# Graph attention: the end of each layer's edge loop rearranged, with shorter last softmax pieces and two quads of sums a slot

## The diff under test

Pieces: twelve of four turns, then one of three turns and one of one. From slot 180 of a layer (HASTE) two quads are summed in a slot where their weights are there; the pieces that end at slots 192 and 204 do two stages of their softmax a slot. In these late quads (from quad 152 on) the bank is zeroed first by a matmul of zeros, and each tile's product is accumulated at its own offset from the quad's first node, so that VectorE adds all 512 columns of the bank at once; in slots 180 to 207 it does so ahead of the slot's picks. The table of slots gives no sums in slots 192 to 196, 205 to 208 and 215; its last sums are in slot 217, where before they were in slot 235. Who makes the late one-hots changes too: ScalarE always two; VectorE two and GpSimd none for sums up to slot 207, then GpSimd two and VectorE none, and one each in the last turn. The offsets are worked out once, before the first attention layer.

```diff
-PIECES = TURNS // PIECE_TURNS
+WHOLE_PIECES = 12
+PIECE_LENGTHS = (PIECE_TURNS,) * WHOLE_PIECES + (3, 1)
+PIECES = len(PIECE_LENGTHS)
+PIECE_AT = [sum(PIECE_LENGTHS[:c]) for c in range(PIECES)]
 PT = PIECE_TURNS * SLOTS
 LAG = PIECE_TURNS + 3
+LAG_QUADS = LAG * QUADS
+ALL_QUADS = TURNS * QUADS
+HASTE = 180
+LATE = HASTE - LAG_QUADS
+LATE_QUADS = ALL_QUADS - LATE
...
+        def dve_quad_places(then, settled):
+
+            late_start = start[:, LATE * QUAD:].rearrange("p (q k) -> p q k", k=QUAD)
+            then(dve.tensor_scalar(quad_at[:], late_start[:, :, 0], float(NW - QUAD * P), None, ALU.min))
+            settled()
+            then(dve.tensor_tensor(tile_in_quad[:].rearrange("p (q k) -> p q k", k=QUAD), late_start,
+                                   quad_at[:].unsqueeze(2).to_broadcast([P, LATE_QUADS, QUAD]), ALU.subtract))
+            dve.memset(zero[:], 0.0)
+
...
+                    whole_edges = WHOLE_PIECES * PT * P
+                    sp.dma_start(order[k][:, 0:WHOLE_PIECES * P].rearrange("t (c p) -> t c p", p=P),
+                                 a["dst_line"][k:k + whole_edges].rearrange("(c t p) -> t c p", t=PT, p=P)).then_inc(order_in.sem, 16)
+                    for c in range(WHOLE_PIECES, PIECES):
+                        first, n = PIECE_AT[c] * SLOTS * P, PIECE_LENGTHS[c] * SLOTS
...
+        STAGES = len(DVE_LINKS) - 1
+        HOP_OF_STAGE = {0: 0, 1: 1, 2: 2, 4: 3, 5: 4, 6: 5}
+        HASTY_PIECE = WHOLE_PIECES - 1
+
+        def first_quad(c):
...
+
+        def stage_slot(c, k):
+
+            return end_quad(c) + (k // 2 if HASTY_PIECE <= c < PIECES - 1 else k)
+
+        def weights_slot(c):
+            return stage_slot(c, STAGES - 1) + 1
+
+        def sums_by_slot():
+
+            found, q, n = {}, 0, LAG_QUADS
+            while q < ALL_QUADS:
+                most = 1 if n < HASTE else 2
+                found[n] = []
+                while len(found[n]) < most and q < ALL_QUADS and weights_slot(piece_of(q)) + (piece_of(q) >= HASTY_PIECE) <= n:
+                    found[n].append(q)
+                    q += 1
+                n += 1
+            return found
+
+        SUMS = sums_by_slot()
+        SUM_SLOT = {q: n for n, quads in SUMS.items() for q in quads}
+        ALL_SLOTS = max(SUMS) + 1
+        RESCALED = {c: weights_slot(c) if c >= HASTY_PIECE else SUM_SLOT[first_quad(c)] for c in range(PIECES)}
+        DRAIN = min(q for q in range(ALL_QUADS) if SUM_SLOT[q] >= ALL_QUADS)
+        LAST = first_quad(PIECES - 1)
+        assert all(RESCALED[c] < SUM_SLOT[first_quad(c)] and SUM_SLOT[first_quad(c) - 1] <= RESCALED[c] for c in range(HASTY_PIECE, PIECES)) and LATE <= DRAIN <= LAST
+
+        def stages_in(n):
+
+            return [(c, k) for c in range(PIECES) for k in range(STAGES) if stage_slot(c, k) == n]
+
+        def onehot_ahead(q):
+
+            return q + 2 if q + 2 < ALL_QUADS and (q + 2 - first_quad(piece_of(q + 2)) >= 2 or piece_of(q + 2) < HASTY_PIECE) else None
+
+        def first_onehots(n):
+
+            return [first_quad(c) + k for c in (0, *range(HASTY_PIECE, PIECES)) if (weights_slot(c) if c else LAG_QUADS) == n for k in range(2)]
+
+        def dve_makes(q):
+            return range(QUAD) if q < LATE else (0, 3) if q < DRAIN else () if q < LAST else (3,)
+
+        def pool_makes(q):
+            return () if q < DRAIN else (0, 3) if q < LAST else (0,)
+
+        def dve_quads(q):
+            return sum(len(dve_makes(x)) > 0 for x in range(q))
+
+        def pool_onehots(q):
+            return sum(len(pool_makes(x)) > 0 for x in range(q))
+
         WEIGHTS_LINK = LINKS - 4
         less_weight = spare[:, row_at + 3 * TILES:row_at + 3 * TILES + LATE_QUADS * QUAD]
         assert row_at + 3 * TILES + LATE_QUADS * QUAD <= NW
+        SUM_BANKS = (4, 5)
+        zero_by_zero = zero[:].bitcast(BF16)
 
...
         def pool_attention():
             gather_loop(table_kv, 2 * D, stashed=True)
-            for q in range(LATE, TURNS * QUADS):
+            for q in range(DRAIN, ALL_QUADS):
                 late_free(pool, q)
-                s, t = slots_of(q)[0], q * QUAD
-                pool.tensor_scalar(OH[:, s, :], ramp[:], place[:, t:t + 1], weight[:, t:t + 1], ALU.is_equal, ALU.mult).then_inc(c_late_pool.sem, 1)
+                for k in pool_makes(q):
+                    s, t = slots_of(q)[k], q * QUAD + k
+                    ins = pool.tensor_scalar(OH[:, s, :], ramp[:], place[:, t:t + 1], weight[:, t:t + 1], ALU.is_equal, ALU.mult)
+                ins.then_inc(c_late_pool.sem, 1)
 
...
+            EVEN_TURNS = HASTE // QUADS - LAG - 1
+            with sp.Fori(0, EVEN_TURNS) as i:
                 for q in range(QUADS):
                     if q % 2:
                         store(i + (LAG - 1), q // 2)
                     load(i, q)
-            with sp.Fori(0, LAG - 1) as i:
-                for q in range(QUADS):
-                    load(i + (TURNS - LAG + 1), q)
+            stores = [(QUADS * t + 2 * h + 1, 0, t, h) for t in range(EVEN_TURNS + LAG - 1, TURNS) for h in range(2)]
+            loads = [(SUM_SLOT[q - QUADS], 1, q // QUADS, q % QUADS) for q in range(EVEN_TURNS * QUADS, ALL_QUADS)]
+            for _, is_load, t, part in sorted(stores + loads):
+                if is_load:
+                    load(t, part)
+                else:
+                    store(t, part)
...
+            for n in range(ALL_SLOTS):
+                t, q = divmod(n, QUADS)
+                for c in range(PIECES):
+                    if end_quad(c) == n:
+                        count, tiles = PIECE_LENGTHS[c] * SLOTS, slice(PIECE_AT[c] * SLOTS, PIECE_AT[c] * SLOTS + PIECE_LENGTHS[c] * SLOTS)
+                        edges = slice(c * P, (c + 1) * P)
+                        if c:
+                            act.wait_ge(c_link.sem, c_link.at((c - 1) * LINKS + LINKS_TO[STAGES - 1]))
+                        act.copy(next_row[:, 0:count], clamp_next_row[:, tiles])
+                        act.activation(clamp_prev[0:count, :], same_prev[0:count, edges], ACT.Copy, bias=-BIG, scale=2 * BIG)
+                        act.activation(clamp_next[0:count, :], same_next[0:count, edges], ACT.Copy, bias=-BIG, scale=2 * BIG).then_inc(c_exp.sem, 1)
+                if n < ALL_QUADS:
+                    act.wait_ge(c_turned.sem, c_turned.at(n + 1))
+                    act.wait_ge(c_scores.sem, c_scores.at(n + 1 - QUADS))
+                    act.copy(quad(KT, q).rearrange("p s d -> p (s d)"), bank[q % 2][:, :]).then_inc(c_kt.sem, 1)
+                    quad_idx(t, q, c_turned)
+                if n < CHUNKS:
+                    act.wait_ge(c_skip.sem, c_skip.at(n + 1))
+                    act.activation(hT[:, cut(n)], bank[4 + n % 2][:, 0:CHUNK], ACT.Identity, bias=skip_bias).then_inc(c_kept.sem, 1)
+                for c in range(PIECES):
+                    if stage_slot(c, 2) + 1 == n:
+                        count = PIECE_LENGTHS[c] * SLOTS
+                        act.wait_ge(c_link.sem, c_link.at(c * LINKS + LINKS_TO[2]))
+                        act.activation(expo[0:count, :], fwd[0:count, :], ACT.Exp, scale=scale)
+                        act.activation(carry[:, 1:2], carry[:, 0:1], ACT.Exp, scale=scale).then_inc(c_exp.sem, 1)
+                for x in first_onehots(n) + [onehot_ahead(x) for x in SUMS.get(n, ())]:
+                    if x is not None and x >= LATE:
+                        act_late_onehots(x)
 
         def pe_attention(skip_terms):
...
+            def sums_of(q):
+                t, part = divmod(q, QUADS)
+                into = bank[SUM_BANKS[q % 2]]
+                if q >= LATE:
+                    n = (q - LATE) * QUAD
+                    _, places = nc.values_load_multi_w_load_instructions(
+                        tile_in_quad[0:1, n:n + QUAD], engines=(PE,), min_val=0, max_val=(QUAD - 1) * P,
+                        skip_runtime_bounds_check_because="a tile holds P nodes at most, and each node has an edge")
+                pe.wait_ge(c_added.sem, c_added.at((q - 1) * QUAD))
+                if q >= LATE:
+                    pe.matmul(into[:, :], zero_by_zero[:, 0:P], zero_by_zero[:, :], start=True, stop=False)
+                if dve_makes(q):
+                    pe.wait_ge(c_onehot.sem, c_onehot.at(dve_quads(q + 1)))
+                if q >= LATE:
+                    pe.wait_ge(c_late_act.sem, c_late_act.at(q + 1 - LATE))
+                if pool_makes(q):
+                    pe.wait_ge(c_late_pool.sem, c_late_pool.at(pool_onehots(q + 1)))
+                quad_loaded(t, part * QUAD)
+                for k in range(QUAD):
+                    s = part * QUAD + k
+                    if q < LATE:
+                        ins = pe.matmul(into[:, k * P:(k + 1) * P], v_rows[:, s, :], OH[:, s, :], start=True, stop=True)
+                    else:
+                        ins = pe.matmul(into[:, bass.ds(places[k], P)], v_rows[:, s, :], OH[:, s, :], start=False, stop=k == QUAD - 1)
```

(183 more changed lines are left out.)

112 lines of the change are left out of this document (51 added, 61 removed).

## What the kernel has to compute

```python
edge_index = jnp.stack([src, dst])              # 106250 edges sorted by dst, 6250 nodes, 128 features, float32
x = _layernorm(x + _L0_gnn_ref(x, edge_index, ...))   # gated messages and a GRU
x = _layernorm(x + _L1_gnn_ref(x, edge_index, ...))   # three attention layers: the change acts here
x = _layernorm(x + _L2_gnn_ref(x, edge_index, ...))   # three layers of mean aggregation
x = _layernorm(x + _L3_gnn_ref(x, edge_index, ...))   # messages weighted by edge features

def _transformer_conv(x, src, dst, Wq, bq, Wk, bk, Wv, bv, Ws, bs):   # one attention layer
    q, k, v, skip = x @ Wq + bq, x @ Wk + bk, x @ Wv + bv, x @ Ws + bs
    logits = jnp.sum(q[dst] * k[src], axis=-1) * (1.0 / jnp.sqrt(d))
    m = jax.ops.segment_max(logits, dst, num_segments=n)
    e = jnp.exp(logits - m[dst])
    z = jax.ops.segment_sum(e, dst, num_segments=n)
    alpha = e / jnp.maximum(z[dst], 1e-16)
    return jax.ops.segment_sum(alpha[:, None] * v[src], dst, num_segments=n) + skip   # ReLU between the layers
```

## Where the time went without the edit

| | us |
|---|---|
| time, median of 3 runs | 7267.54 (7262.19 to 7269.05) |
| span of the profiled execution | 7258.5 |
| TensorE busy | 5523.8 (76%) |
| GpSimd busy | 4967.8 (68%) |
| VectorE busy | 4794.6 (66%) |
| ScalarE busy | 2129.8 (29%) |

### One profiled run, no edit

The page is one execution under the profiler, slowest core; times in us unless marked ns, Lnnn a source line. Parts: engine busy times, 40 slices in busy tenths (PEclk is TensorE's granted clock), DMA queues, the critical chain, the costliest instruction groups (busy, mean ns, idle before and its releaser), DMA issues. The chain is left out here.

```text
span 7258.5 us, 119802 instructions
## 1 busy us (share of the span) xinstructions
PE 5523.8 (76%) x30113; PEld 4158.0 (57%) x30113; DVE 4794.6 (66%) x20894; ACT 2129.8 (29%) x5508; POOL 4967.8 (68%) x5173
## 2 busy tenths in 40 slices
PE   4576577677777777777777767789898996898887
PEld 4433344466666556666556656566665665676665
DVE  7986578466666556666646666664545556888887
ACT  1044443211111411111411111343333333544454
POOL 5777774677777477777477777647475673777774
PEclk7687888788888878888878888899999998989898
DMA  9433352577777467777567777667566662222222
GB/s 307 131 84 82 77 116 49 171 209 207 209 209 207 145 197 206 211 207 210 162 178 209 207 205 208 180 176 210 160 206 187 201 206 82 56 56 56 56 57 54
DMA packets 911600, 1151.24 MB, mean 159 GB/s; under 512 B 143137, under 2 KB 676193, under 8 KB 911009
## 3 DMA queue, kind: packets, MB, share of 16 engines
q1 hardware_dynamic: 689200, 673.54, 30.8%
q0 software_dynamic: 202464, 461.07, 23.7%
q10 hardware_dynamic: 19346, 9.66, 0.5%
HBM read 882.09 MB, written 261.74 MB: 158 GB/s over the span
## 5 line engine op out<-in xcount | busy, mean ns | idle before, releaser
L487 POOL DMA_INDIRECT G<-table_kv,idx x2496 | 2382.7, 955 | 937.6 <-issue 744.7
L1591 DVE SCALAR_TENSOR_TENSOR sums<-ramp,place,bank 128x128 f32<-128x128 f32 x2496 | 717.9, 342 | 1195.8 <-PE bank L1538 1071.6
L1529 PE MATMUL bank<-ident,G 128*128 128x128 f32 x2496 | 659.8, 339 | 734.1 <-DMA G<-table_kv,idx 726.0
L1976 POOL DMA_INDIRECT G<-table_h,src_idx x864 | 823.9, 954 | 482.5 <-issue 258.4
L1510 ACT COPY slab<-bank 128x512 f32<-128x512 f32 x624 | 365.3, 585 | 2492.6 <-PE bank L1529 2489.4
L487 POOL DMA_INDIRECT G<-table_h,idx x832 | 829.8, 997 | 298.1 <-issue 228.8
L1538 PE MATMUL bank<-qT,slab 128*128 x4992 | 914.3, 340 | 104.3 <-issue 87.6
L1529 PEld LDWEIGHTS bank<-ident,G 128*128 128x128 f32 x2496 | 388.5, 165 | 959.0 <-DMA G<-table_kv,idx 913.4
L1538 PEld LDWEIGHTS bank<-qT,slab 128*128 128x128 f32 x4992 | 801.8, 244 | 205.0 <-issue 204.5
L534 PE MATMUL bank<-OH,sums 128*128 128x128 f32 x4992 | 852.1, 326 | 70.6 <-DVE sums L523 39.8
L534 PEld LDWEIGHTS bank<-OH,sums 128*128 128x128 f32 x4992 | 767.1, 235 | 105.0 <-DVE OH L514 87.9
(11 more groups left out here) (342 smaller groups left out, 8750.1 us busy)
## 6 DMA issues: line engine op xcount, KB each, us to landing
stash<-G SPq DMA_DIRECT2D x312, 512.0 KB
sums<-stash SPq DMA_DIRECT2D x624, 256.0 KB
sums<-adjacency SPq DMA_DIRECT2D x294, 522.5 KB
adjacency<-same SPq DMA_DIRECT2D x49, 1184.0 KB
same<-adjacency SPq DMA_DIRECT2D x90, 522.5 KB
G<-table_kv,idx POOLq DMA_INDIRECT x2496
sums<-adjacency SPq DMA_DIRECT2D x48, 408.0 KB
table_kv<-G SPq DMA_DIRECT2D x72, 256.0 KB, 3.1
```

The source lines that it names most:

```text
L487: pool.indirect_dma_start(G[:, s, 0:width], None, tab, bass.IndirectOffsetOnAxis(ap=idx[:, s:s + 1], axis=0)).then_inc(c_gather[s].sem, 16)
L1529: ins = pe.transpose(bank[q % 2][:, (s % QUAD) * P:(s % QUAD + 1) * P], G[:, s, 0:D], ident[:])
L1591: ins = dve.scalar_tensor_tensor(scratch[:, s % QUAD, :], ramp[:], place[:, bass.ds(t * SLOTS + s, 1)], bank[2 + q % 2][:, (s % QUAD) * P: ...
L1976: pool.indirect_dma_start(G[:, s, 0:D], None, table[l], bass.IndirectOffsetOnAxis(ap=src_idx[:, DENSE + t:DENSE + t + 1], axis=0)).then_in ...
```

## On the chip

Run time stayed within half a per cent, down by 0.48%.

| | before | after |
|---|---|---|
| time, median, us | 7268.3 (7262.19 to 7271.05) | 7238.28 (7223.36 to 7241.22) |
| ratio after to before, 95% interval | | 0.9952 (0.9940 to 0.9963) |
| span of the profiled execution, us | 7258.5 | 7239.4 |
| gathers of quads 176 to 207, mean of three layers, us | 160.1 | 165.3 |
| drain of a layer, mean of three, us | 70.9 | 54.4 |

A forecast was written before the change was run, and what follows sets the result against it. Gathers were taken to set the slots at 5.03 us until a layer's last gather, then ScalarE the drain at 1.94 us a quad. Gaining 23 us and giving back 10 nets near 13 a layer, 39 in all: 7228 us, between 7198 and 7263.

The forecast's parts named there:

- The gain in the drain: End of each attention layer: the drain falls from 63 to 40 us, a gain of 23 us a layer, 69 us in all.
- the time given back in the gathers: 20 slots a layer with two quads' sums run half a microsecond over the gathers' 5.03 us: 10 us a layer.
- ScalarE sets the pace of the drain, at 1.94 us a quad: Drain before: two distance passes, two Relu passes and the negated weights on ScalarE add up to 1.94 us a quad.
- 16 quads in the drain for 28: When a layer's gathers stop, 16 quads of sums are left instead of 28; drain 40 us for 63.
- sixteen quads in 31 us, and 9 us that nothing covers: Drain after: ScalarE's one-hots take about 31 us; last piece's softmax, weights and first one-hots add some 9 us uncovered.
- a hurried slot takes 5.5 us for 5.03: Slots with two quads' sums beside gathers: TensorE, alternating between both clocks, averages 5.5 us against the gathers' 5.03.
- the rival, hurried slots held at the low clock and 7318 us: TensorE at 7 us or more a hurried slot costs 40 us more a layer; kernel near 7318 us; chance of slower 0.12.

## Afterwards

### Why the prediction was right in time and wrong in cause

**The total.** Forecast were 7228 us, between 7198 and 7263, from 13 us a layer; measured 7238.28 us, ratio 0.9952. That the time held was in part luck. The gain in the drain (the time from a layer's last gather to the first step behind its sums) was forecast at 23 us and the time given back in the gathers at 10; measured were 16.5 and 5.2. Both terms were too large, and their errors nearly cancel: 13 us a layer forecast, 11.3 measured. And the gain was put down to the wrong part of the change.

**The main cause.** The kernel is faster because each of the last quads is summed in one PSUM bank and added in one step of 512 columns. With that alone, in the change's own loops but with all softmax pieces four turns long and one quad's sums a slot, the ratio was 0.9942 (0.9925 to 0.9958), and the drain fell from 70.9 to 57.3 us with all 28 quads left in it. With the rest of the change and four additions of 128 columns a quad the ratio was 0.9997 (0.9987 to 1.0006). The four additions of neighbouring tiles overlap in SBUF, so the kernel lets each wait for the one before; with one one-hot they held VectorE 1.84 us a quad, in a drain where TensorE waited for them 11.8 us in 40. One addition takes 0.69 us. Three additions in a row take 1.12 us, so they start 0.42 us apart, and four take 3 x 0.42 + 0.29 = 1.55 us. The Trainium skill, page "VectorE: DVE Perf Modes", section on the TRN2 errata, gives (N + 151) / 0.96 ns for an fp32 addition, 691 ns at 512 columns, and says that many small tiles pay a fixed part each; these traces have means of 681 to 688 ns at 512. By that formula an estimate for 128 columns is 291 ns, where these traces have 287, and for four such additions 1.16 us, where the traces have 1.55 with the waits between them.

**The step that failed: ScalarE sets the pace of the drain, at 1.94 us a quad.** The forecast added the mean durations of five ScalarE operations, but operations in a row overlap: two distance passes of 386 ns are through in 0.68 us, two Relu passes of 486 ns in 0.88 us, and ScalarE without a gap makes its share of a quad in 1.59 us. In the kernel before it had 0.25 us to spare in every 1.84 us; the chain of additions on VectorE set the pace. Had VectorE's rows been laid out in time, the chain would have stood out. ScalarE comes to the front only behind the wide addition: then it runs without a gap, and most quads that have nothing beside them take 1.6 us.

**The step: 16 quads in the drain for 28.** Fewer quads were to be the whole gain. They're worth little here: on top of the wide additions, two quads a slot with pieces of four turns took the drain from 57.3 to 50.2 us and cost the gathers 5 us; the shorter last pieces then made the drain longer, 54.4 us. The three timed ratios, 0.9942, 0.9939 and 0.9952, can't be told apart by their intervals. Part of what fewer quads gained was lost in the order of VectorE's work: with the whole change, but the additions ahead of the softmax's links in the drain, the ratio was 0.9928 (0.9911 to 0.9945), and gathers and drain together took 212.9 us a layer against 218.1 with the wide additions alone. These two intervals still overlap.

**The step: sixteen quads in 31 us, and 9 us that nothing covers.** The forecast read the drain before from 3505 to 3568 us, 63 us, where from the last gather to the step behind the sums it is 71.0; between the forecast's own marks, by the same 8 us, the drain after is about 47 us (55.5 - 8), not 40. The uncovered time had the right size at another place: no sum is made until 14.1 us behind the last gather, 9 us of it behind the forecast's mark, because the softmax of the three-turn piece ends only then. The last four quads, too, took about what was forecast. The miss lies in the twelve quads between, 31 us and not the 23 that 12 x 1.94 us makes: they take turns with the last piece's softmax, whose every hop (a step through TensorE) stands behind two quads' matmuls and whose links on VectorE stand ahead of the additions. With that softmax left out the drain was 41.7 us, with the additions put ahead of the links 48.2 us, of 54.4.

**The step: a hurried slot takes 5.5 us for 5.03.** A hurried slot holds two quads' sums. The term was mis-sized: the last 32 quads' gathers took 5.2 us more, not 10, and nearly all of it lies in a few pauses between gathers (5.2 us a layer in the mean, for 0.3 before); apart from them the slots keep the gathers' pace. The forecast took TensorE's clock to alternate as before. In the hurried stretch of the second layer, with 322 matmuls for 232 in 55 us, the granted clock was 0.94 for 0.79, and it rose in the other layers too (0.97 for 0.88, 0.90 for 0.81). The Trainium skill, page "TensorE: Matmul & The Clock Gate", Part 1, says "activity releases the throttle"; in these stretches the trace agrees. So the rival, hurried slots held at the low clock and 7318 us, didn't come either.

**The order of VectorE.** The forecast gave it no price. With VectorE's picks of logits ahead of the additions in these slots, the last 32 quads' gathers took 190.0 us for 160.1, and the kernel is slower than before, 1.0081 (1.0064 to 1.0098): two quads a slot are cheap only with the additions first.

Open: what makes the pauses in which the gathers lose their 5.2 us. The trace puts some down to the store of the value rows, the longest, 3.58 us, among them, and others to nothing; no run took one of them away.

### What to carry to other kernels

Before pricing a stage by busy times, lay one period of each engine out in time: durations of independent instructions overlapped here and added up to too much (1.94 us for 1.59), those of a dependent chain had waits between them and added up to too little (4 x 0.29 us for 1.55). Several small read-modify-writes of overlapping windows are a chain; collecting them in one PSUM bank at run-time offsets and adding once took the chain away and by itself gained as much as the whole change. A rearrangement that looks like the main thing (fewer items left for the tail) should be run without the small edit that came with it, and the small edit without the rearrangement.

### What the runs showed of the hardware

With more work TensorE's granted clock was higher: with 39 per cent more matmuls in the hurried stretch of the second layer it went from 0.79 to 0.94, and a sum's matmul took 284 ns in the mean for 329. In the 30 us behind that stretch, mostly without sums, it was lower than before, 0.65 for 0.88. In the drain with the last softmax among the sums, TensorE waited between its bursts and the records show 0.50 over whole stretches of 5 us, with eight matmuls in 1.92 us; the same eight took 1.05 to 1.15 us at 1.00. Additions of 128 columns that depend on each other started 0.42 us apart, while an addition behind an independent one-hot started 0.26 us after it, before the one-hot, 0.34 us long, had ended.
